# A graph kernel: second heads, relation messages and the first sum's listed steps put in another order

## The chip, the cores and the metric

One core of a Trainium2 chip runs the kernel as one launch. The metric is the device time of that launch in microseconds (us).

## The reference

Four residual blocks over a graph of 3125 nodes with 64 features and 103125 edges, each on `h = max(layernorm(x), 0)`:

```python
x = x + segment_sum(h[src], dst)                                    # first sum
x = x + relu(segment_sum((h @ W[type])[src] * norm, dst))           # relations
x = x + propagate(h, edge_index)                                    # K = 3 products
x = x + attention(h)                                                # 5 layers, 2 heads
```

In an attention layer the score of an edge is `leaky_relu(x_i.att + (x_j + e).att)`, the weights are a softmax over the edges that share a target, and the outputs of the two heads are averaged.

## The kernel before

Edges are sorted on the device by target into 25 blocks of 128 nodes (`NB`). Of each block, most edges lie in 37 dense tiles ("cells"), and the rest in a list of **steps** of 10 x 128 edges. With this input there is one listed step a block. Every engine runs its own program, written out by hand; they meet at semaphores, so the order on an engine is the order of its code. The DMA queue SP likewise takes its loads and stores in order. A `drain` on VectorE (DVE) lets its program go on only when its pipeline is empty; `value_load` (L1777, `block_at`) fetches a number from SBUF into a register of the engine's program.

**First sum.** For a block `b`, DVE makes one-hot rows of its cells (`picked`, L1797), TensorE (PE) transposes them in 19 units (L972), ScalarE (ACT) casts each unit to `pick` (L1261) and PE multiplies with it (L984) into `bank[6]`. `added` puts that on `x` (L1807), after which PE may begin the next block's products. `picks_out` on SP stores `pick`, `parts` and `attrs` for later layers and loads the next cells. `listed` handles the block's step: SP loads `est` (L593), GpSimd (POOL) copies the indices (L795) and issues ten gathers (L781) into `rows`, DVE sums groups of five rows (L1826), PE adds them to `bank[7]` (L995) and `added` adds that to `x` (L1810). There is one `est` and one `rows` buffer, and POOL's next step waits for PE's sum of the last.

**Relations.** While a dense matrix is built for the third block (`dense_turn`, `related`), 62 chunks of 13 x 128 edges are taken in between, 86 windows (chunk and target block) in all: DVE makes `rel_norm` and `rel_msg` (L1913), PE adds 13 products to the kept sum (`sums`, L1055 and L1058), ACT keeps the sum (L1297).

**Attention.** Step `n` does the cells of block `n` and listed step `n`. DVE, in `step`: below_max (L2126), first head's product (`first_product`, L2040), targets (L2074), edge attributes (L2048), weights of the listed step (`weigh`, L2132), sum of the first head (`first_head`, L2030), scores of the next step (`scored_cells`, `score`, L2106), sum of the second head (`second_head`, L2059), adding of the listed rows (`add`, L2144), and the new maximum (`raise_max`, L2114 to L2122), on which PE's `maxima` and so the next step wait. The second head's products come from ACT: `weighed`, 38 instructions (L1344). PE, in a step: maxima, transposed one-hots, the last units of the next block's rows, the listed rows' sum (L1163), four units of the block after (L1141), and `across`, the transposes of the scores (L1108) that `raise_max` reads.

Of the kernel before, what the change touches and what calls it, by code (L numbers as in the profile page):

```python
# [15 lines left out]
K = 5  # L16
Q = 2
# [41 lines left out]
def gnn_kernel(nc, nodes, x_in, src_in, dst_in, type_in, norm_in, attr_in, attrT_in, w1_in, wcat_in,  # L59
# [47 lines left out]
    with ExitStack() as ctx:  # L107
# [167 lines left out]
        rel_msg = sb("rel_msg", [P, CH, FEAT])  # L275
        rel_norm = sb("rel_norm", [P, CH])
# [91 lines left out]
        s_est = sem("s_est")  # L368
# [14 lines left out]
        s_windows = sem("s_windows")  # L383
# [25 lines left out]
        s_z0 = sem("s_z0")  # L409
# [63 lines left out]
        pass0, pass3 = Pass("sum", 1), Pass("gat", 2)  # L473
# [63 lines left out]
        def _(sp):  # L537
# [59 lines left out]
            sp.wait_ge(s_z0, 1)  # L597
            load_cells(0, 0)

            def picks_out(b, p, last=False):  # L600
# [6 lines left out]
                first = of_block(sp, first_i, b, 0)  # L607
                end = of_block(sp, end_i, b, 1)
                with sp.Fori(first, end) as step:
                    sp.wait_ge(s_estP, step + 1)  # L610
                    sp.wait_ge(s_estD, step + 1)
                    load_step(step, 0, s_est)
# [5 lines left out]
                             ).then_inc(s_attrst[p], 16)  # L618

# [3 lines left out]
            picks_out(NB - 1, 0, last=True)  # L623

# [110 lines left out]
        def _(pool):  # L735
# [50 lines left out]
            pool.wait_ge(s_z0, 1)  # L786
            nc.gpsimd.iota(node_no, [[1, NBK * P]], base=0, channel_multiplier=0).then_inc(s_node_no, 1)
            pairsA = pairs_of(pool)
            steps0 = of_block(pool, end_i, NB - 1, 1)
            pool.wait_ge(s_tab0, 16)  # L790
            with pool.Fori(0, steps0) as step:
                pool.wait_ge(s_est, step * 16 + 16)
                pool.wait_ge(pass0.summed, step + 1)
                pool.sem_inc(aside, 1)
                nc.gpsimd.tensor_copy(at[0][:], est[0][:, :, C_SRC]).then_inc(pass0.idx, 1)  # L795
                pool.wait_ge(pass0.idx, step + 1)
                pool.sem_inc(s_estP, 1)
                for t in range(SLOTS):
                    gather(table0, rows[0], FEAT, at[0], t, pass0.landed[0])
# [43 lines left out]
        def _(pe):  # L843
# [19 lines left out]
            pe.wait_ge(s_windows, 1)  # L863
# [100 lines left out]
            def turned(b, p):  # L964
                for u in range(UNITS + 2):
                    if u < UNITS:
# [9 lines left out]
                    if u >= 2:  # L976
# [5 lines left out]
                        for n in range(v * UNIT, min((v + 1) * UNIT, NH)):  # L982
# [5 lines left out]
                nc.tensor.matmul(bank[7][:, 0:FEAT], identb[:], zerosb[:, 0:FEAT], start=True, stop=False,  # L988
                                 skip_group_check=True)
                first = of_block(pe, first_i, b, 0)  # L990
                end = of_block(pe, end_i, b, 1)
                with pe.Fori(first, end) as step:
                    pe.wait_ge(pass0.hot, step + 1)
                    for q in range(Q):
                        mm = nc.tensor.matmul(bank[7][:, 0:FEAT], hot[0][:, q, :], rsum[:, q, :],  # L995
                                              start=False, stop=False, skip_group_check=True)
                    mm.then_inc(pass0.summed, 1)

            pe.wait_ge(s_z0, 1)
            whole(pe, turned)  # L1000
# [48 lines left out]
            def sums(chunk, k, i):  # L1049

                lo, hi, off = windows_of(pe, chunk)
                with pe.Fori(lo, hi) as b:
                    pe.wait_ge(m_msg, b + off + 1)
# [159 lines left out]
        def _(act):  # L1213

            act.sem_inc(s_locTc, 2)
            act.wait_ge(s_windows, 1)
# [76 lines left out]
            def kept_sums(chunk, k, i):  # L1293
                lo, hi, off = windows_of(act, chunk)
                with act.Fori(lo, hi) as b:
                    act.wait_ge(m_sum, b + off + 1)
                    nc.scalar.copy(rel_sum[:, bass.ds(b * FEAT, FEAT)], bank[7][:, 0:FEAT]).then_inc(m_kept, 1)  # L1297
# [94 lines left out]
        def _(dve):  # L1392
# [6 lines left out]
            for credit, amount in ((s_pick, UNITS), (s_turned, UNITS), (s_packed, 1), (s_kept, 3), (s_sumE, 2), (s_pickst[0], 16),  # L1399
                                   (s_pickst[1], 16), (s_attrst[0], 32), (s_attrst[1], 32), (e_partfree, 2), (s_sumfree, 1),  # L1400
                                   (s_estP, 1), (s_estD, 1), (m_used, PER_TURN), (m_msg, BASE), (m_sum, BASE), (m_kept, BASE), (s_dinit[1], 1), (s_ranked, 2),
# [3 lines left out]
            dve.sem_inc(pass0.summed, 1)  # L1405
# [115 lines left out]
            dve.sem_inc(s_windows, 1)  # L1521
# [265 lines left out]
            dve.sem_inc(s_z0, 1)  # L1787
# [13 lines left out]
            def added(b):  # L1801

                end = of_block(dve, end_i, b, 1)
                xb = x[:, bass.ds(b, 1), :].rearrange("p a c -> p (a c)")
                dve.wait_ge(s_sumE, b + 3)
                for part in range(3):
                    V.tensor_tensor(xb, xb, bank[6][:, (2 - part) * FEAT:(3 - part) * FEAT], ALU.add)  # L1807
                    dve.drain()
                dve.wait_ge(pass0.summed, end + 1)
                V.tensor_tensor(xb, xb, bank[7][:, 0:FEAT], ALU.add).then_inc(s_sumfree, 1)  # L1810

            def listed(b):

                first = of_block(dve, first_i, b, 0)
                end = of_block(dve, end_i, b, 1)
                with dve.Fori(first, end) as step:
                    dve.wait_ge(s_est, step * 16 + 16)
                    dve.wait_ge(pass0.summed, step + 1)
                    V.tensor_copy(row_loc[:, bass.ds(step * Q, Q)],
                                  est[0][:].rearrange("p (q k) w -> p q k w", k=K)[:, :, 0, C_LOCAL])  # L1820
                    V.tensor_copy(srcL[:, bass.ds(step * SLOTS, SLOTS)], est[0][:, :, C_SRC])
                    dve.drain()
                    dve.sem_inc(s_estD, 1)
                    one_hots(step, 0)
                    dve.wait_ge(pass0.landed[0], step * (16 * SLOTS) + 16 * SLOTS)
                    V.tensor_reduce(rsum[:], rows[0][:, :, 0:FEAT].rearrange("p (q k) c -> p q c k", k=K), AX_X, ALU.add)  # L1826
                    dve.drain()
                    dve.sem_inc(pass0.hot, 1)

            def cells_of(b, p, first=False):  # L1830
                dve.wait_ge(s_ebuf[p], b * 8 + (16 - 8 * p))
                picked(b, p, range(0, 6))
                if not first:
                    added(b - 1)
                picked(b, p, range(6, UNITS))
                listed(b)

            cells_of(0, 0, first=True)
            whole(dve, cells_of, first=1)
            added(NB - 1)  # L1840
            dve.drain()
# [55 lines left out]
            def messages(chunk, k, i):  # L1897
                t = bass.ds(chunk * CH, CH)
                lo, hi, off = windows_of(dve, chunk)
                if k == 0:  # L1900

                    dve.wait_ge(m_sum, lo + off)
# [4 lines left out]
                with dve.Fori(lo, hi) as b:  # L1907
                    V.scalar_tensor_tensor(rel_norm[:], column(0)[:, t], iota_row[:, bass.ds(b, 1)], column(1)[:, t],
                                           ALU.is_equal, ALU.mult)
                    dve.drain()  # L1910

                    dve.wait_ge(m_sum, b + off)
                    V.tensor_tensor(rel_msg[:], relrows[k], wide(rel_norm[:], FEAT), ALU.mult)  # L1913
                    dve.drain()
                    dve.sem_inc(m_msg, 1)
# [56 lines left out]
            with dve.Fori(0, LAYERS) as l:  # L1972
# [178 lines left out]
                def step(i, p, cells_too):  # L2151
# [10 lines left out]
                    blk, next_blk = block_at(n), block_at(n + 1)  # L2162
                    targets(next_blk)
                    if cells_too:
                        attributes_cells(n, p)
                    dve.wait_ge(g_ex, ahead)
                    weigh(p)
# [5 lines left out]
                    if cells_too:  # L2173
# [118 lines left out]
```

## Time and profile before

| | us |
|---|---|
| three runs, median (lowest to highest) | 7518.73 (7516.91 to 7524.33) |
| the profiled execution, its own time | 7527.22 |
| its span in the trace | 7525.5 |
| busy: PE, DVE, POOL, ACT | 4718.4, 4438.6, 3451.5, 2623.1 |

The span runs from the first instruction to the last; 1.7 us of the profiled execution lie around it. A busy share is an average over stages with different limits, so each stage is read by itself: the pace of its loop, then which wait ends last there.

### The profile page before, as it was taken

The numbers are of one execution on the slowest core, as the hardware profiler recorded it, in microseconds if no ns is written. First come the engines' busy times: TensorE is split into PE (matmuls) and PEld (weight loads), VectorE is DVE, ScalarE is ACT, GpSimd is POOL, SyncE is SP. The second block draws the span as 40 slices with busy tenths as digits, with TensorE's granted clock in tenths as the row PEclk, the third lists the DMA queues.
The fourth block names the chain that finished last, engine by engine and source line by source line (L and its number), as shares of the span: only waits on it lengthen the run. The fifth ranks groups of instructions, "written<-read, shape, count | busy, mean of one in ns | idle before, by whom it ended". The sixth has DMA issues, their size and how long they took to land.

```text
span 7525.5 us, 170276 instructions
## 1 busy us (share of the span) xinstructions
PE 4718.4 (63%) x54765; PEld 4191.3 (56%) x54844; DVE 4438.6 (59%) x11145; ACT 2623.1 (35%) x9051; POOL 3451.5 (46%) x3472
## 2 busy tenths in 40 slices
PE   4555554456567777877554666666566656656666
PEld 3444444455525665656454665566566656656665
DVE  4555554444424444444316887688678868876886
ACT  1111111144420000000002665466356636663664
POOL 4777776744407766665002443344244424442442
PEclk6555556677757666666787776777677767776776
DMA  5111111155523222221344333333333333333333
GB/s 200 23 23 23 23 23 22 28 112 112 117 101 89 79 68 77 66 80 55 127 165 110 87 86 63 72 87 87 47 87 87 81 57 85 86 62 79 87 87 38
DMA packets 524391, 581.03 MB, mean 77 GB/s; under 512 B 333405, under 2 KB 404754, under 8 KB 501810
## 3 DMA queue, kind: packets, MB, share of 16 engines
q1 hardware_dynamic: 416434, 483.69, 21.4%
q0 software_dynamic: 107776, 95.21, 10.0%
q8 instruction: 78, 1.28, 0.1%
q14 instruction: 103, 0.84, 0.0%
HBM read 427.12 MB, written 151.50 MB: 77 GB/s over the span
## 4 chain that ended last, share of the span: by engine, by line
PE 29%; ACT 20%; DVE 16%; issue 10%; POOL 10%; DMA 7%; DVEq 5%; SPq 2%; ACTq 0%; POOLq 0%
ACT room L1344 14%; PE bank L1058 6%; POOL cells L761 6%; DVE acc L2059 5%; PE bank L1141 5%; PE bank L1039 4%; ACT rel_more L1361 4%; POOL rows L781 2%; DMA room<-dense 2%; DMA rows<-table,at 2%; PE bank L1069 1%; PE bank L1199 1%; PE bank L1011 1%; POOL sortedA L761 1%; DVE rel_msg L1913 1%
## 5 line engine op out<-in xcount | busy, mean ns | idle before, releaser
L781 POOL DMA_INDIRECT rows<-table,at x1600 | 1559.5, 975 | 2712.1 <-ACT at L1318 1375.0
L1141 PE MATMUL bank<-zp,pick 128*128 128x66 bf16 x27375 | 1062.1, 205 | 233.3 <-ACT room L1333 151.3
L1141 PEld LDWEIGHTS bank<-zp,pick 128*128 128x128 fp8e4 x27375 | 1044.0, 106 | 285.1 <-issue 277.2
L1344 ACT ACTIVATE room<-room,exE 128x64 f32<-128x64 f32 x4750 | 1154.8, 395 | 17.3 <-DVEq L2060 17.3
L761 POOL DMA_INDIRECT cells<-chunkA,chunk_at x806 | 842.1, 1045 | 393.1 <-issue 293.4
L1163 PE MATMUL bank<-rel_more,hot 128*128 128x162 f32 x2600 | 650.9, 437 | 261.8 <-ACT rel_more L1361 247.5
L1163 PEld LDWEIGHTS bank<-rel_more,hot 128*128 128x128 f32 x2600 | 616.7, 300 | 269.5 <-issue 250.9
L2059 DVE TENSOR_REDUCE acc<-room 128x3078 f32 (+1 forms) x125 | 419.8, 3358 | 126.5 <-ACT room L1344 125.4
L2030 DVE TENSOR_TENSOR room<-room 128x1539 f32<-128x1539 f32 x625 | 470.2, 752 | 39.4
L1115 PE MATMUL bank<-newmax,edge_y 128*128 128x2 f32 x540 | 121.0, 328 | 530.6 <-DVEq L2120 530.6
L1115 PEld LDWEIGHTS bank<-newmax,edge_y 128*128 128x128 f32 x540 | 109.5, 284 | 562.7 <-DVEq L2120 562.7
L781 POOL DMA_INDIRECT tbl<-table,rel_at x338 | 352.2, 1042 | 116.2 <-issue 95.1
L1333 ACT COPY room<-bank 128x462 f32<-128x462 f32 x750 | 330.7, 504 | 171.2 <-PE bank L1141 171.2
L1889 DVE TENSOR_SCALAR acc<-h,srcL 128x1664 bf16<-128x1664 int16 (+1 forms) x500 | 309.7, 671 | 134.5 <-PE bank L1039 125.0
L781 POOL DMA_INDIRECT rel_more<-table,rel_at x312 | 332.0, 1064 | 107.1 <-issue 87.8
L1039 PE MATMUL bank<-acc,hotb 128*128 128x512 bf16 (+1 forms) x1700 | 339.2, 355 | 36.8 <-DVE acc L1889 35.5
L1261 ACT CAST pick<-bank 128x512 fp8e4<-128x512 f32 (+1 forms) x475 | 253.6, 571 | 305.1 <-PE bank L972 303.7
L1221 ACT CAST acc<-bank 128x512 bf16<-128x512 f32 x248 | 125.5, 506 | 643.9 <-PE bank L872 643.8
L2040 DVE TENSOR_TENSOR room<-room,exE 128x2432 f32<-128x2432 f32 x125 | 336.7, 2694 | 1.2
L1361 ACT ACTIVATE rel_more<-rows,ex 128x64 f32<-128x64 f32 x1300 | 324.4, 337 | 0.0
L1058 PE MATMUL bank<-rel_msg,edge_y 128*128 128x64 f32 x1456 | 322.2, 421 | 0.0
L1058 PEld LDWEIGHTS bank<-rel_msg,edge_y 128*128 128x128 f32 x1456 | 317.3, 333 | 0.0
(374 smaller groups left out, 9096.7 us busy)
## 6 DMA issues: line engine op xcount, KB each, us to landing
pick<-picks SPq DMA_DIRECT2D x150, 1168.0 KB, 6.4
room<-dense SPq DMA_DIRECT2D x75, 800.0 KB, 4.3
attrE<-attrs SPq DMA_DIRECT2D x125, 314.5 KB, 2.8
picks<-pick SPq DMA_DIRECT2D x25, 1168.0 KB, 4.7
rows<-table,at POOLq DMA_INDIRECT x1600
est<-sortedA SPq DMA_DIRECT2D x165, 150.0 KB, 2.6
dense<-room SPq DMA_DIRECT2D x25, 832.0 KB, 3.6
dense<-room SPq DMA_DIRECT2D x25, 768.0 KB, 3.7
```

What stands on the lines that cost most here:

```text
L761: nc.gpsimd.indirect_dma_start(table, bass.IndirectOffsetOnAxis(ap=chunk_at[c][:, t:t + 1], axis=0), chunkA[c][:, t, :], None).then_inc(pu ...
L781: nc.gpsimd.indirect_dma_start(buffer[:, t, 0:width], None, table, bass.IndirectOffsetOnAxis(ap=index[:, t:t + 1], axis=0)).then_inc(lande ...
L1039: mm = nc.tensor.matmul(bank[base_bank + n][:, 0:z - a], hotb[:, j // K, :], in_src[j % NSRC][:, a:z], start=False, stop=False, skip_group ...
L1058: mm = nc.tensor.matmul(bank[7][:, 0:FEAT], rel_hot[k % 2][:, t, :], rel_msg[:, t, :], start=False, stop=(t == CH - 1), skip_group_check=True)
L1141: mm = nc.tensor.matmul(unit_at[p][u][:, k * GW:(k + 1) * GW], pick[p][:, n, :], zp[:, t // RANKS * GROUP + half, part * GW:(part + 1) * G ...
L1163: mm = nc.tensor.matmul(list_at[p], hot[p][:, q, :], val[:, q * K + j, :, :].rearrange("p h c -> p (h c)"), start=(q + j == 0), stop=(q == ...
L1333: nc.scalar.copy(rowsE[p][:, lo:hi, :].rearrange("p t c -> p (t c)"), unit_at[p][u][:, 0:(hi - lo) * GW]).then_inc(e_kept, 1)
L1344: ins = nc.scalar.activation(inner[:, 0:FEAT, t], rowsE[p][:, t, 0:FEAT], ACT.Copy, scale=exE[p][:, t * HEADS + 1:t * HEADS + 2])
L1361: ins = nc.scalar.activation(val[:, t, 1, 0:FEAT], rows[p][:, t, 0:FEAT], ACT.Copy, scale=ex[:, t * HEADS + 1:t * HEADS + 2])
L2030: V.tensor_tensor(v[:, 0:n, :], v[:, 0:n, :], v[:, n:2 * n, :], ALU.add)
L2040: V.tensor_tensor(valE[:, 0, :, 0:FEAT], rowsE[p][:, :, 0:FEAT], wide(exv[:, :, 0], FEAT), ALU.mult).then_inc(e_val0, 1)
L2059: V.tensor_reduce(second, inner, AX_X, ALU.add)
```

## The change

Three places are altered.

1. **First sum.** `est` and `rows` are used in two buffers; POOL waits for the sum of rows two steps back (`pass0.hot`) and not for PE's sum. Step `n` is listed behind block `n`'s picks as before, but PE sums it within the next block's units (`listed_sum`, ahead of unit 6) and DVE adds it behind the next block's picks (`listed_added`). Two steps, 24 and 25, follow the last block; the second of them is new.
2. **Relations.** `rel_msg` is made in 7 and 6 parts of the 13; PE starts on the first while DVE makes the second, and each part is free again when PE has summed that part. PE adds the kept sum before it waits for messages.
3. **Attention.** Step `n` no longer sums its second head nor adds its listed rows at its end. `settled(n)` does both in step `n + 1`, behind `targets`; the attributes go behind `weigh`.

```diff
-            with pool.Fori(0, steps0) as step:
-                pool.wait_ge(s_est, step * 16 + 16)
-                pool.wait_ge(pass0.summed, step + 1)
+            with pool.Fori(0, pairsA) as i:
+                for p in range(2):
+                    n = i * 2 + p
+                    pool.wait_ge(s_est[p], i * 16 + 16)
+                    pool.wait_ge(pass0.hot, n + 1)
...
+            def listed_sum(n, p):
+                pe.wait_ge(pass0.hot, n + 3)
+                for q in range(Q):
+                    mm = nc.tensor.matmul(bank[7][:, 0:FEAT], hot[p][:, q, :], rsum[:, q, :],
+                                          start=(q == 0), stop=(q == Q - 1))
+                mm.then_inc(pass0.summed, 1)
+
-            def turned(b, p):
+            def turned(b, p, first=False):
                 for u in range(UNITS + 2):
+                    if u == 6 and not first:
+                        listed_sum(b - 1, 1 - p)
...
-                    for t in range(CH):
-                        mm = nc.tensor.matmul(bank[7][:, 0:FEAT], rel_hot[k % 2][:, t, :], rel_msg[:, t, :],
-                                              start=False, stop=(t == CH - 1), skip_group_check=True)
-                    mm.then_inc(m_sum, 1)
+                    for part, (t0, t1) in enumerate(MSG_PARTS):
+                        pe.wait_ge(m_msg, (b + off) * 2 + (part + 1))
+                        for t in range(t0, t1):
+                            mm = nc.tensor.matmul(bank[7][:, 0:FEAT], rel_hot[k % 2][:, t, :], rel_msg[:, t, :],
+                                                  start=False, stop=(t == CH - 1), skip_group_check=True)
+                        mm.then_inc(m_sum, 1)
...
+                def settled(n, p):
+
+                    second_head(n, p)
+                    dve.drain()
+                    add(block_at(n), l * pairsA * 2 + n, first + n + 1, p)
...
                     targets(next_blk)
+                    if settle:
+                        settle()
+                    dve.wait_ge(g_ex, ahead)
+                    weigh(p)
                     if cells_too:
                         attributes_cells(n, p)
```

DVE at the end of an attention step, where the step's scores (`edge_y`) are handed to PE. Before:

```order
L2106 SCALAR_TENSOR_TENSOR edge_y<-hot,row_max,far 128x128 x4
L2058 REGISTER_ALU
L2059 ISA
L2059 TENSOR_REDUCE acc<-room 128x81
L2141 ISA
L2144 ISA
L2144 SCALAR_TENSOR_TENSOR acc<-acc,keep,bank 128x81
L2144 ISA
L2144 SCALAR_TENSOR_TENSOR acc<-acc,keep,bank 128x81
L2113 ISA
L2114 TENSOR_REDUCE gmax<-bank 128x2
```

Changed, the same place:

```order
L2132 TENSOR_REDUCE row_max<-alpha 128x4
L2137 SCALAR_TENSOR_TENSOR edge_y<-hot,row_max,far 128x128 x4
L2144 ISA
L2145 TENSOR_REDUCE gmax<-bank 128x2
L2148 REGISTER_ALU
```

Nothing is left between the scores and the maximum over their transposes (`gmax`). The moved work now stands early in the next step, behind `tgt_q`, with a load of the block's number of its own (`block_i`) behind the second head's sum:

```order
L2105 COPY tgt_q<-a_tgt 128x2
L2089 REGISTER_ALU
L2090 ISA
L2090 TENSOR_REDUCE acc<-room 128x81
L1793 ISA
L1793 TENSOR_LOAD block_i
L1793 ISA x2
L2172 ISA
L2175 ISA
L2175 SCALAR_TENSOR_TENSOR acc<-acc,keep,bank 128x81
```

Before, that number was loaded beside the next block's, ahead of `tgt_q`, while the first head's product ran.

PE in the first sum, at the listed step (`rsum`). Before it stood at the end of a block, behind two loads of step numbers:

```order
L506 TENSOR_LOAD end_i
L506 ISA x2
L992 UNCONDITIONAL_BRANCH
L992 ISA
L995 MATMUL bank<-rsum,hot 128x64 x2
L992 REGISTER_ALU
L992 COMPARE_AND_BRANCH
```

Changed, it stands among the next block's units:

```order
L1006 MATMUL bank<-zp,pick 128x192 x4
L978 REGISTER_ALU
L980 MATMUL bank<-rsum,hot 128x64 x2
L989 REGISTER_ALU
L994 MATMUL bank<-identb,room 128x128 x4
L1000 REGISTER_ALU
```

No block's units wait any longer for its own predecessor's gathers at their beginning.

## Rows read from the trace of the kernel before

**Rows 1.** Busy time by stage, the first sum: PE, PEld, DVE, ACT, POOL; clock, DMA share, GB/s.
```profile
1497.00:2109.00 612.00, 355.88 (x3775) 329.16 (x3775) 254.71 (x1151) 281.16 (x526) 247.79 (x277) 0.71 0.53 116
```

**Rows 2.** Groups of instructions, first sum: count, busy us, mean ns, idle before and its releaser.
```profile
L1826 DVE TENSOR_REDUCE rsum<-rows 128x128 f32<-128x640 f32 x25 | 31.7, 1269 | 319.4 <-DMA rows<-table,at 319.4
L781 POOL DMA_INDIRECT rows<-table,at x250 | 238.7, 955 | 95.3 <-issue 76.4 <-POOL at L795 18.9
```

**Rows 3.** One line's instructions: the first sum's row sums, first and last start.
```profile
L1826 DVE TENSOR_REDUCE rsum<-rows x25: 1267/1268/1279, 1528.3 to 2105.0; 128x128 f32<-128x640 f32 x25
```

**Rows 4.** Timeline of DVE, first sum: start us, us, what, idle before and its releaser.
```profile
1673.32 1.27 DVE L1826 TENSOR_REDUCE rsum<-rows 128x128 f32<-128x640 f32 x1 [18.70 <-DMA rows<-table,at]
1679.01 5.01 DVE L1797 TENSOR_SCALAR room<-h,room 128x256 bf16<-128x256 int16 x25
1691.69 1.27 DVE L1826 TENSOR_REDUCE rsum<-rows 128x128 f32<-128x640 f32 x1 [6.91 <-DMA rows<-table,at]
```

**Rows 5.** Timeline of POOL, beside those picks.
```profile
1683.41 1.07 POOL L781 DMA_INDIRECT rows<-table,at  x1 [0.30 <-issue]
```

**Rows 6.** Timeline of ACT, the casts of the same block.
```profile
1683.46 6.84 ACT L1261 CAST pick<-bank 128x512 fp8e4<-128x512 f32 x13 [0.16 <-PE bank L972]
```

**Rows 7.** Waits in the relations: us in total, times, longest.
```profile
PE bank L1055 <- DVEq L1914: 261.0, 86, 7.5
...
DVE rel_msg L1913 <- PE bank L1058: 196.4, 61, 5.7
```

**Rows 8.** Timelines of PE and ACT, two windows of the relations that follow each other.
```profile
2733.89 5.75 PE L1058 MATMUL bank<-rel_msg,edge_y 128*128 128x64 f32 x26
2739.78 0.21 ACT L1297 COPY room<-bank 128x64 f32 x1 [7.26 <-PE bank L1058]
2740.89 0.69 PE L1055 MATMUL bank<-room,ident 128*128 x2 [1.25 <-DVEq L1914]
```

**Rows 9.** Busy time and granted clock of a stretch within those windows; columns as Rows 1.
```profile
2733.00:2741.00 8.00, 6.34 (x29) 6.17 (x29) 3.29 (x4) 0.21 (x1) 5.52 (x5) 0.50 0.09 17
```

**Rows 10.** Waits in the attention layers.
```profile
DVE acc L2059 <- ACT room L1344: 125.4, 114, 1.3
```

**Rows 11.** Timeline of DVE, the end of an attention step.
```profile
4352.60 1.14 DVE L2106 SCALAR_TENSOR_TENSOR edge_y<-hot,row_max,far 128x128 f32<-128x128 f32 x4
4354.73 3.36 DVE L2059 TENSOR_REDUCE acc<-room 128x3078 f32 x1 [0.99 <-ACT room L1344]
4358.45 0.51 DVE L2144 SCALAR_TENSOR_TENSOR acc<-acc,keep,bank 128x81 f32 x2 [0.36 <-issue]
4359.12 0.69 DVE L2114 TENSOR_REDUCE gmax<-bank 128x2 f32<-128x512 f32 x1 [0.16 <-issue]
```

**Rows 12.** Timeline of PE, the same step.
```profile
4345.49 4.55 PE L1163 MATMUL bank<-rel_more,hot 128*128 128x162 f32 x20 [2.04 <-ACT rel_more L1361]
4349.88 5.46 PE L1141 MATMUL bank<-zp,pick 128*128 128x66 bf16 x168
4355.18 0.63 PE L1108 MATMUL bank<-ident,edge_y 128*128 128x128 f32 x4
```

**Rows 13.** Timelines of DVE and PE, a layer's first scores, with nothing in between.
```profile
4068.91 1.14 DVE L2106 SCALAR_TENSOR_TENSOR edge_y<-hot,row_max,far 128x128 f32<-128x128 f32 x4
4069.58 1.21 PE L1108 MATMUL bank<-ident,edge_y 128*128 128x128 f32 x4 [7.97 <-DVE edge_y L2106]
4070.83 0.69 DVE L2114 TENSOR_REDUCE gmax<-bank 128x2 f32<-128x512 f32 x1 [0.78 <-PE bank L1108]
```

**Rows 14.** Loads of block numbers: DVE's program (ns min/median/max), and a step without cells.
```profile
L1777 DVEq TENSOR_LOAD <-block_i x265: 297/309/325, 4058.1 to 7468.9; - x133
...
4660.99 0.17 DVE L2074 COPY tgt_q<-a_tgt 128x2 f32 x1 [1.40 <-issue]
```

**Rows 15.** Timeline of PE, the slowest listed sum and units.
```profile
4070.58 7.62 PE L1141 MATMUL bank<-zp,pick 128*128 128x66 bf16 x168
...
4673.81 5.77 PE L1163 MATMUL bank<-rel_more,hot 128*128 128x162 f32 x20 [0.42 <-DVEq L2135]
```

More of the change, by code:

```diff
@@ L618, in picks_out @@
                              ).then_inc(s_attrst[p], 16)
+                if not last:
+                    load_est(b + 2, p)
             with sp.Fori(0, (NB - 1) // 2) as i:
@@ L987, in turned @@
                 mm.then_inc(s_sumE, 1)
[L988 to L1000, printed above, removed]
+            pe.wait_ge(s_t0, 2)
+            turned(0, 0, first=True)
+            whole(pe, turned, first=1)
+            with pe.Fori(0, pairsA - NB // 2) as i:
+                for p in range(2):
+                    listed_sum(i * 2 + (NB - 1 + p), p)
             pe.wait_ge(s_w1, 80)
@@ L1806, in added @@
                 for part in range(3):
[L1807 to L1828, printed above, removed]
@@ L1830, in cells_of, with listed_added @@
-            def cells_of(b, p, first=False):
+                    add = V.tensor_tensor(xb, xb, bank[6][:, (2 - part) * FEAT:(3 - part) * FEAT], ALU.add)
+                    if part < 2:
+                        dve.drain()
+                add.then_inc(s_sumfree, 1)
+            def listed_added(n):
+                xb = x[:, bass.ds(block_at(n), 1), :].rearrange("p a c -> p (a c)")
+                dve.wait_ge(pass0.summed, n + 1)
+                V.tensor_tensor(xb, xb, bank[7][:, 0:FEAT], ALU.add)
@@ new lines, in listed @@
+            def listed(n, p, i):
+                dve.wait_ge(s_est[p], i * 16 + 16)
+                V.tensor_copy(row_loc[:, bass.ds(n * Q, Q)],
+                              est[p][:].rearrange("p (q k) w -> p q k w", k=K)[:, :, 0, C_LOCAL])
+                V.tensor_copy(srcL[:, bass.ds(n * SLOTS, SLOTS)], est[p][:, :, C_SRC])
+                dve.drain()
+                dve.sem_inc(s_estD, 1)
+                one_hots(n, p)
+                dve.wait_ge(pass0.landed[p], i * (16 * SLOTS) + 16 * SLOTS)
+                V.tensor_reduce(rsum[:], rows[p][:, :, 0:FEAT].rearrange("p (q k) c -> p q c k", k=K), AX_X, ALU.add)
+                dve.drain()
+                dve.sem_inc(pass0.hot, 1)
@@ new lines, in _ @@
+            listed(0, 0, 0)
+            with dve.Fori(0, NB // 2 - 1) as i:
+                cells_of(i * 2 + 1, 1)
+                listed(i * 2 + 1, 1, i)
+                cells_of(i * 2 + 2, 0)
+                listed(i * 2 + 2, 0, i + 1)
+            cells_of(NB - 2, 1)
+            listed(NB - 2, 1, NB // 2 - 1)
+            cells_of(NB - 1, 0)
+            added(NB - 1)
+            with dve.Fori(0, pairsA - NB // 2) as i:
+                for p in range(2):
+                    n = i * 2 + (NB - 1 + p)
+                    listed(n, p, i + NB // 2)
+                    dve.drain()
+                    listed_added(n)
@@ L2172, in step @@
                     score(ahead, 1 - p, turn, est_turn)
[L2173 to L2176 removed]
+                    if not cells_too:
+                        add(block_at(n), l * pairsA * 2 + n, ahead, p)
                     raise_max(next_blk, ahead, 1 - p)
@@ L2185, in _ @@
                 raise_max(blk, first, 0)
-                with dve.Fori(0, NB // 2) as i:
-                    for p in range(2):
-                        step(i, p, True)
+                step(0, 0, True)
+                with dve.Fori(0, NB // 2 - 1) as i:
+                    step(i, 1, True, lambda: settled(i * 2, 0))
+                    step(i + 1, 0, True, lambda: settled(i * 2 + 1, 1))
+                step(NB // 2 - 1, 1, True, lambda: settled(NB - 3, 0))
                 first_product(NB - 1, 0)
+                dve.wait_ge(g_maxe, first + NB)
+                settled(NB - 2, 1)
                 attributes_cells(NB - 1, 0)
```

87 lines of the change are left out of this document (43 added, 44 removed).

## The prediction

> **What bounds it now.** I read the busy time by stage first, then in each of the three altered stages the pace of its loop, and last the wait that ends latest there. In the first sum no engine is near full: PE 356 of 612 us, DVE 255, and the DMA engines 0.53 of the time [rows 1]. The groups by line show where the rest goes: DVE stands 319.4 us before its 25 row sums, waiting for gathered rows [rows 2]. The row sums start from 1528.3 to 2105.0, so a block takes (2105.0 - 1528.3) / 24 = 24.0 us [rows 3]. The timeline shows the reason: 18.70 us of idling before one row sum, 6.91 before the next [rows 4]. A step's `est`, its indices and its ten gathers run one behind the other, and only after the last step has been summed. In the relations the waits tell it: PE stands 261.0 us before its 86 windows, and DVE 196.4 us in 61 of them before it may overwrite the messages that PE is reading [rows 7]. The timeline of two windows shows 1.25 us of idle PE between them [rows 8]. In the attention layers DVE waits 125.4 us, in 114 of 120 steps, for ACT's 38 products of the second head [rows 10]; the rest of a step it works without a pause.
>
> **First sum.** The chain of `est`, indices, gathers and row sum now has two buffers, so it may take two blocks' time. What remains as a floor for a block: the DMA engines, 0.53 x 612 / 25 = 13.0 us [rows 1]; POOL, (238.7 + 95.3) / 25 = 13.4 us for ten gathers with the gaps before them [rows 2]; ACT's 19 casts, 19 x 6.84 / 13 = 10.0 us [rows 6]. As a ceiling I take 18.4 us, the distance of two row sums where `est` came early (1691.69 - 1673.32) [rows 4]. I choose 15.5: it is nearest POOL's 13.4, and 2 us above it because the transfers would then fill 13.0 / 15.5 = 84% of the DMA engines' time, so that `est` and gathers land later than now. That saves 24 x (24.0 - 15.5) = 205 us. Behind the last block two steps run alone, the second of them new: per step the row sum of 1.27 us [rows 3] and about 3 for copies, PE's sum, a load and an add, an estimate; 9 us together. Net **-196 us**, between -245 (13.4) and -125 (18.4). SP issues `est` now ahead of the next cells, and the cells later by that; they have nearly a block's time left. PE's sum of the step moves into the next block's units; it is as long as before.
>
> **Relations.** Of two windows in a row, PE now waits only until ACT has kept the sum. The kept sum's copy starts at 2739.78, that is 0.14 us after the products' end (2733.89 + 5.75), takes 0.21, and needs a hand-over back of about 0.1: 0.45 in place of 1.25 [rows 8]. 61 x 0.8 = 49 us. The other 25 windows stand behind dense work; each waits (261.0 - 61 x 1.25) / 25 = 7.4 us [rows 7, 8]. There PE's product with the kept sum, some 0.5 us, moves ahead of the wait, and the first part of the messages is ready about 0.45 us sooner, an estimate: half of what the 1.25 holds besides the hand-over. 25 x 0.95 = 24 us. Together **-72 us**; bounds -50 (hand-overs of 0.3) and -85. DVE's second part and the chunk's next one-hots lie beside PE's 5.75 us [rows 8].
>
> **Attention.** In 23 steps of each layer, 115 in all, the end of the step loses the wait, 125.4 / 120 = 1.05 us [rows 10], and gets two costs. First, the block's number is loaded behind a drain, where nothing runs on DVE; before, the load lay beside the first head's product. A load itself has a median of 309 ns; two of them with their checks made a gap of 1.40 us beside an instruction of 0.17 [rows 14]. So it costs 0.31 to 0.79; I take 0.7, nearest the pair, which is the same code. Second, the maximum over the transposed scores follows the scores directly. Second head and add (3.36 and 0.51 us) had covered PE's transposes; the maximum then came 0.16 us behind the add [rows 11]. At a layer's start nothing covers them, and it comes 4070.83 - 4070.05 = 0.78 us behind the scores, with transposes of 1.21 us; in mid-layer they take 0.63 [rows 12, 13]. So 0.2 to 0.78 in place of 0.16; I take 0.5, since half of the 0.58 between the two lengths is saved. Third, 0.1 for the values of more waits, an estimate. Net per step -1.05 + 0.7 + 0.35 + 0.1 = +0.1; 115 x 0.1 = 12 us. Per layer, the first step loses second head, gap, add and gap (3.36 + 0.36 + 0.51 + 0.16 = 4.4) [rows 11] and pays 0.5, the work behind the last gets 4.4 + 0.7, and ACT may start the last block's second head only behind that of the block before, some 0.6: +1.8, five times 9. **+21 us**, between -70 (load 0.31, transposes nearly hidden) and +68 (0.79, 0.78). So the removed wait is, by my sum, paid back by what it had covered.
>
> What else moves: `weigh` comes about 3 us later, so `g_val` does, and with it PE's listed sum, which now waits 2.04 us for ACT [rows 12]; POOL's gathers and SP's `est` behind `g_val` have a step of slack. The attributes' buffer is released some 6 us later, and behind that wait SP's next `est` and `pick` loads queue; they are needed a step later.
>
> **Sum.** 7527.2 - 196 - 72 + 21 = 7280 for the profiled execution, which stands 8.5 us above the median of the runs: **7272 us** against 7518.7.
>
> **Rivals.**
> *Attention gains the whole wait.* If load and transposes cost nothing, 115 x 1.05 - 9 = 112 us are gained in place of 21 lost: 7139 us. For it: the wait is real in 114 steps. Against it: both costs have rows where nothing covers them [rows 13, 14].
> *The first sum is held by gathers.* POOL issues gathers beside DVE's picks in every block now. If picks blocked it for as long as they run, 37 x 5.01 / 25 = 7.4 us [rows 4] on 13.4 make 20.8 us a block: 7272 + 24 x 5.3 = 7400 us. Against it: a gather issued beside the picks took 1.07 us where the mean is 0.955 [rows 2, 5]. The Trainium skill (SBUF — State Buffer, "Who interferes with whom") has a rule that speaks for it: VectorE in certain modes and GpSimd lock each other out of a shared port for a whole instruction. By that rule the time would be this rival's; the row shows a tenth of a microsecond.
> *Slower: PE arrives late at the scores.* PE's units end at 4355.34, 1.6 us after the scores at 4353.74 [rows 11, 12], which hurts nobody while the second head follows. The settled work (4.4 + 0.7) delays the scores by 5.1 us, `weigh` lets PE's listed sum start some 2.5 later, so the units would end 5.1 - 2.5 - 1.6 = about 1 us before the scores. It decides if listed sum and units take over 1 us longer. With the slowest of each, 5.77 and 7.62 in place of 4.55 and 5.46 [rows 12, 15], they take 3.4 longer, and every step would be 2.3 longer: 120 x 2.3 = 276, 7548 us. Against it: PE has no more pauses than before, and the slow rows come from a layer's start and end.
> *The first sum's pipe does not form*, because another wait (cells, stores of `pick`) holds each block at 24 us: 7272 + 196 = 7468 us. Against it: DVE's 319 us wait for nothing but rows [rows 2].
> *PE's clock rises in the relations.* Through these windows the granted clock is 0.50, 1.2 of 2.4 GHz [rows 9]. If the shorter pauses brought it to the upper level, products of 5.75 us would take half: 86 x 2.9 = 249, 7023 us. Against it: it stays at 0.50 within 5.75 us of unbroken products. The Trainium skill (TensorE: Matmul & The Clock Gate, "What's actually happening") says that activity releases the throttle; by that rule this case would come, and no stretch of these rows shows it.
>
> **How the numbers follow.** Forecast 0.66, gathers hold 0.12, attention gains all 0.08, no pipe 0.05, slower 0.04, clock 0.03, anything else 0.02. The forecast's own terms reach from 7519 - 245 - 85 - 70 = 7119 to 7519 - 125 - 50 + 68 = 7412 if all lie at one end, which is unlikely; I take in the cases at 7139 and 7400: 7135 to 7410. A measurement of this kernel can tell about 0.2% from no change, 15 us. Only the slower case is above that, and between them lies next to nothing: faster 0.95, same 0.01, slower 0.04.
>
> **What would show it.** Right: the first sum lasts about 415 us, row sums 15 to 16 us apart with small idle before them; PE's windows in the relations 0.45 us apart; in the attention layers no wait for L1344's successor on DVE, but 0.5 us before the maximum named to PE's transposes, over 1 us before the adds, and a step as long as before. Wrong: row sums still above 18 us apart; a step of the layers shorter by 1 us (load or transposes hidden) or longer by 2 (PE's units end behind the scores).

## The result and the profile after

The changed kernel takes **7282.73 us** (median of four runs, 7277.95 to 7292.66) against 7517.82 us before (four runs): a ratio of 0.9687, 95% interval 0.9671 to 0.9704. The profiled execution took 7277.95 us, its span is 7276.2. I forecast 7272 us.

Four marks in each trace show where the time went: the first dense product (the end of the first sum), the last product of the relations, the layers' first scores and their last `drop`.

| stage (us) | before | after | difference | forecast |
|---|---|---|---|---|
| up to the first dense product | 2271.4 | 2066.8 | -204.6 | -196 |
| from there to the relations' last product | 1348.7 | 1266.5 | -82.2 | -72 |
| propagation, to the first scores | 448.8 | 446.7 | -2.1 | 0 |
| attention layers, to the last `drop` | 3414.1 | 3453.8 | +39.7 | +21 |

**First sum.** The busy time by stage, in the stretch of the loop (columns as [rows 1]), the row sums as one line's instructions, and POOL's timeline at one step:

```profile
1500.00:1900.00 400.00, 306.03 (x3750) 283.22 (x3750) 255.09 (x1154) 280.46 (x525) 257.21 (x286) 0.89 0.83 173
```

```profile
L1842 DVE TENSOR_REDUCE rsum<-rows x26: 1268/1291/1322, 1521.1 to 1900.4; 128x128 f32<-128x640 f32 x26
```

```profile
1720.50 1.01 POOL L792 DMA_INDIRECT rows<-table,at  x1 [0.30 <-issue]
1725.33 0.20 POOL L808 CAST at<-est 128x10 int32<-128x10 f32 x1 [3.82 <-DMA est<-sortedA]
1726.32 0.95 POOL L792 DMA_INDIRECT rows<-table,at  x1 [0.79 <-POOL at L808]
```

A row sum comes every (1900.4 - 1521.1) / 25 = 15.2 us where it was 24.0 [rows 3]; the DMA engines are at 0.83 where they were at 0.53 [rows 1]. PE's granted clock is 0.89 in this stretch where it was 0.71, and PE is busy for 306 us in place of 356 on about as many products; the forecast had no term for that, and what it is worth in time was not tried. DVE's idling before the row sums fell from 319.4 us [rows 2] to 105.6 in 25 of them. What is late next is `est` itself: here POOL stands 3.82 us before it can copy the indices.

**Relations.** PE's timeline, two windows that follow each other:

```profile
2501.27 0.68 PE L1070 MATMUL bank<-room,ident 128*128 x2 [0.50 <-ACT room L1314]
2501.75 5.75 PE L1075 MATMUL bank<-rel_msg,edge_y 128*128 128x64 f32 x26
2508.00 0.69 PE L1070 MATMUL bank<-room,ident 128*128 x2 [0.50 <-ACT room L1314]
2508.48 5.75 PE L1075 MATMUL bank<-rel_msg,tmp 128*128 128x64 f32 x26
```

The pause is 0.50 us and ends with ACT's kept sum; it was 1.25 and ended with DVE's messages [rows 8]. The products last 5.75 us as before.

**Attention.** DVE's waits over the whole trace (us in total, times, longest), and its timeline at a step's end and the beginning of the next, with PE's beside it:

```profile
DVE acc L2175 <- issue: 140.8, 120, 1.3
DVE gmax L2145 <- PE bank L1125: 78.2, 130, 3.0
DVE room L2079 <- issue: 31.6, 115, 0.3
DVE acc L2090 <- ACT room L1361: 4.6, 5, 0.9
```

```profile
4046.28 0.69 DVE L2145 TENSOR_REDUCE gmax<-bank 128x2 f32<-128x512 f32 x1 [0.53 <-PE bank L1125]
...
4051.75 3.35 DVE L2090 TENSOR_REDUCE acc<-room 128x3078 f32 x1
4056.37 0.51 DVE L2175 SCALAR_TENSOR_TENSOR acc<-acc,keep,bank 128x81 f32 x2 [1.27 <-issue]
...
4058.55 2.04 DVE L2079 TENSOR_TENSOR room<-attrE,exE 128x646 f32<-128x646 f32 x2 [0.27 <-issue]
```

```profile
4058.37 5.32 PE L1180 MATMUL bank<-rel_more,hot 128*128 128x162 f32 x20 [4.16 <-DVEq L2166]
4063.52 5.46 PE L1158 MATMUL bank<-zp,pick 128*128 128x66 bf16 x168
4069.54 0.96 PE L1125 MATMUL bank<-ident,edge_y 128*128 128x128 f32 x4 [0.56 <-DVE edge_y L2137]
```

The wait for ACT's second head is gone, 125.4 us [rows 10] to 4.6. In its place stand a gap before the adds (1.27 us here, 0.36 before [rows 11]), a wait for PE's transposes, and one not foreseen, 0.27 us before the attributes. In this step PE's units end at 4068.98 and its transposes still wait 0.56 us for the scores: PE isn't late. The longest wait before the maximum, 3.0 us, stands elsewhere: in the first step of each layer the maximum waits 1.1 to 3.0 us, because PE is still at its units there (see below).

### The profile page after: what moved, and what is told of

Its sections match the earlier page's. It is cut to its first block, busy times and chain, and to the rows that moved or that the text cites. A ratio compares the mean times of both kernels' runs of the same rounds, so it can differ in the third digit from the quotient of the medians.

```text
span 7276.2 us, 169718 instructions
## 1 busy us (share of the span) xinstructions
PE 4696.6 (65%) x54822; PEld 4122.0 (57%) x54823; DVE 4459.4 (61%) x11237; ACT 2636.1 (36%) x9051; POOL 3569.0 (49%) x3483
## 4 chain that ended last, share of the span: by engine, by line
DVE 28%; PE 25%; DVEq 14%; issue 12%; POOL 10%; DMA 6%; ACT 2%; SPq 2%; ACTq 0%; POOLq 0%
PE bank L1075 7%; POOL cells L772 6%; DVE room L2061 6%; DVE acc L2090 5%; PE bank L1055 5%; DVEq L2091 3%; POOL rows L792 3%; DMA room<-dense 2%; DVEq L2081 2%; DVEq L1793 2%; DVE edge_y L2137 2%; PE bank L1086 2%; DMA rows<-table,at 1%; PE bank L1216 1%; PE bank L1027 1%
## 5 line engine op out<-in xcount | busy, mean ns | idle before, releaser
L792 POOL DMA_INDIRECT rows<-table,at x1610 | 1678.5, 1043 | 2636.4 <-DVEq L2166 1201.0
L1180 PE MATMUL bank<-rel_more,hot 128*128 128x162 f32 x2600 | 681.4, 451 | 484.9 <-DVEq L2166 458.1
L1180 PEld LDWEIGHTS bank<-rel_more,hot 128*128 128x128 f32 x2600 | 644.9, 312 | 495.7 <-DVEq L2166 468.0
L1075 PE MATMUL bank<-rel_msg,edge_y 128*128 128x64 f32 x1456 | 323.6, 422 | 123.5 <-DVE rel_msg L1944 123.5
L1055 PE MATMUL bank<-acc,hotb 128*128 128x512 bf16 x1750 | 346.1, 356 | 30.6 <-DVE acc L1919 30.6
L1561 DVE SCALAR_TENSOR_TENSOR acc<-bank,key_c,after 128x128 bf16<-128x128 f32 x962 | 272.3, 347 | 73.4 <-PE bank L897 58.6
L892 PE MATMUL bank<-identb,key_p 128*128 128x128 bf16 x806 | 186.1, 301 | 196.5 <-DVE acc L1561 196.4
```

The lines of the kernel that those rows point to most:

```text
L792: nc.gpsimd.indirect_dma_start(buffer[:, t, 0:width], None, table, bass.IndirectOffsetOnAxis(ap=index[:, t:t + 1], axis=0)).then_inc(lande ...
L1055: mm = nc.tensor.matmul(bank[base_bank + n][:, 0:z - a], hotb[:, j // K, :], in_src[j % NSRC][:, a:z], start=False, stop=False, skip_group ...
L1180: mm = nc.tensor.matmul(list_at[p], hot[p][:, q, :], val[:, q * K + j, :, :].rearrange("p h c -> p (h c)"), start=(q + j == 0), stop=(q == ...
```

## The experiments

Each ran four times beside the kernel before on the same chip; ratios are to that. Stage lengths are of the profiled execution.

### Each part by itself

Three kernels have one part of the change each, on the kernel before; the fourth has the first two, so the layers' code is that of before. `sum_only` ran a second time as `sum_again`.

> The first sum's part alone, on the kernel before. Theory: the parts are independent, and this one gives what the stage marks of the two traces differ by there, about 202 us less: 7518 - 202 = 7316 us, the first sum's row sums 15 us apart. Rival: a share of that gain depends on the other parts (the relations or the layers start in another clock or with other transfers under way); then this stage is again 202 us shorter, but later stages give some of it back, and the time is above 7330.

> The relations' part alone, on the kernel before. Theory: about 82 us less by the stage marks: 7518 - 82 = 7436 us, with PE's pause between two windows of one chunk at 0.45 us or less in place of 1.25. Rival: some of the 82 us came from the first sum's other program, which leaves gathers and stores in another state when the relations begin; then this kernel gains under 60 us (above 7458).

> The attention layers' part alone, on the kernel before. Theory: the 40 us by which the layers became longer come from DVE's program itself (the load of the block's number, the uncovered transposes, the gap before the attributes, ACT's wait at a layer's end): 7518 + 40 = 7558 us, between 7545 and 7570. Rival: the layers became longer because the earlier stages left PE and DMA otherwise, and the moved second head is worth what its wait was, so that this kernel is level or faster than before, 7398 to 7520 us.

> The changed kernel with the attention layers' part undone. Theory: 7283 - 40 = 7243 us, faster than either kernel, and the layers as long as before. Rival: the layers are longer for another reason than their part; then this kernel is level with the changed one, 7275 to 7290, or slower.

> The same kernel as sum_only once more, to see whether the 13 us by which it stood above its expectation belong to it. In its trace the first sum is as short as in the changed kernel, and the propagation, which no part touches, took 472 us in place of 456. Theory: that length comes with this kernel's timing, and comes again: 7324 to 7335 us with a propagation of 468 to 475. Rival: it is chance of one chip or one run; then 7310 to 7320 us and 452 to 460.

| | median us | ratio (95% interval) | to first dense product | relations | propagation | layers |
|---|---|---|---|---|---|---|
| sum_only | 7329.31 | 0.9749 (0.9732 to 0.9765) | 2066.5 | 1348.9 | 464.0 | 3409.1 |
| sum_again | 7331.64 | 0.9749 (0.9732 to 0.9765) | 2064.4 | 1348.8 | 464.1 | 3406.7 |
| relations_only | 7439.24 | 0.9898 (0.9882 to 0.9915) | 2270.1 | 1266.4 | 445.9 | 3401.7 |
| attention_only | 7566.51 | 1.0066 (1.0049 to 1.0082) | 2272.5 | 1346.1 | 455.2 | 3452.4 |
| old_attention | 7239.58 | 0.9632 (0.9616 to 0.9648) | 2072.1 | 1265.8 | 448.5 | 3402.7 |

Each part does by itself what the stage marks said: the first sum and the relations come out within 6 us in whichever kernel they stand, and the layers are as long in `attention_only` as in the changed kernel. The rival of `attention_only` fell: the loss is the layers' own. `old_attention` beats the changed kernel, so the third part was better left out as it stands. Of these only `sum_only` missed, by 13 us, and its second run has the same excess: the propagation, which nothing touched, is 464 us there twice, against 449 before. (The expectation of `sum_again` counts that stage from 8 us further ahead: 472 and 456.) So the time that came is about that of the rival, 7330 us: the first sum's own gain is whole, and a later stage gives some of it back.

The waits of `old_attention` beside those of the changed kernel price the layers' loss, since the first two parts are the same. First three waits of `old_attention`, then all idling before the maximum, in `old_attention` and in the changed kernel:

```profile
DVE acc L2090 <- ACT room L1361: 126.9, 115, 1.3
...
DVE acc L2175 <- issue: 47.9, 120, 0.4
...
DVE gmax L2145 <- issue: 19.8, 123, 0.2
```

```profile
L2145 DVE TENSOR_REDUCE gmax<-bank 128x2 f32<-128x512 f32 x135 | 93.4, 692 | 25.8 <-issue 19.8 <-PE bank L1125 6.0
L2145 DVE TENSOR_REDUCE gmax<-bank 128x2 f32<-128x512 f32 x135 | 93.4, 692 | 80.9 <-PE bank L1125 78.2 <-issue 2.6
```

Over the 115 steps that got the moved work, DVE's mean idling in a step changes by -1.10 us before the second head (1.10 to 0.00), +0.78 before the adds (0.40 to 1.18), +0.38 before the maximum (0.16 to 0.54) and +0.28 before the attributes (0.00 to 0.28). That adds up to +0.34; smaller pauses elsewhere in the step get 0.20 shorter, and DVE's instructions take 0.13 more. So a step is +0.27 longer: from one maximum to the next it lasts 23.96 us in the mean, against 23.69.

That is 115 x 0.27 = 31 of the 3453.8 - 3402.7 = 51 us by which the layers are longer. The other 20 lie at the layers' edges. The first step of a layer gets only 2.95 us shorter, although a whole second head and add leave it: nothing delays its scores, PE is still at its units when they are ready, and the maximum waits 1.98 us in the mean of the five layers where it waited 0.16. The last block's step gets 5.65 us longer, the step without cells behind it 0.27. Together these are 5 x 2.97 = 15 us, and 5 us lie between the layers, where kernels with the same layers differ by 2 us a layer.

### The load behind the drain

```diff
-                    next_blk = block_at(n + 1)
+                    last_blk = block_at(last_n) if settle else None
+                    next_blk = block_at(n + 1)
                     targets(next_blk)
                     if settle:
-                        settle()
+                        settle(last_n, 1 - p, last_blk)
```

> The changed kernel, with the block's number for the settled rows loaded beside the next block's, ahead of the targets and under the first head's product, as before. Theory: the load behind the drain is what makes the gap before the adds 1.17 us in place of 0.40; the gap returns to 0.4 and 115 steps get 0.75 us shorter: 7283 - 86 = 7197 us. Rival: the gap is the drain and the two waits (for the kept weights and for PE's listed sum), which stay; then 7275 to 7290 us with the gap still over 1 us.

Measured: 7204.53 us, ratio 0.9580 (0.9564 to 0.9596), layers 3369.7 us, which is 84.1 less than the changed kernel's. The wait before the adds, in this kernel:

```profile
DVE acc L2175 <- issue: 55.4, 120, 0.6
```

It fell by 85 us, so the load behind the drain was nearly the whole of that gap's growth of 93 us: 0.71 us a step. Beside the next block's load, under the first head's product of 2.69 us, it costs at most what is left of the growth, 7.5 us in 120 times.

### The uncovered transposes

On `number_early`, the last two adds of the first head's sum go behind the scores:

```diff
-                        first_head(n)
+                        odd = first_head(n)
                         scored_cells(n + 1, 1 - p)
                     score(ahead, 1 - p, turn, est_turn)
+                    if cells_too:
+                        first_head_end(n, odd)
```

> As number_early, and the last two adds of the first head's sum (0.24 us each) moved behind the scores, ahead of the wait for the maximum. Theory: DVE's wait for PE's transposes (78 us in 130 times, 0.6 each) is then covered by that work as the second head covered it before: about 0.45 us less in 120 steps, 54 us: 7143 us. Rival: PE's transposes come later too, since PE is still at its units when the scores arrive 0.6 us sooner; then the wait only changes its place, and the time is that of number_early, 7190 to 7205 us.

Measured: 7142.86 us, ratio 0.9502 (0.9486 to 0.9518), layers 3312.2 us, 57.5 less than in `number_early`. DVE's timeline of this kernel and its wait for the transposes:

```profile
4037.63 1.15 DVE L2143 SCALAR_TENSOR_TENSOR edge_y<-hot,row_max,far 128x128 f32<-128x128 f32 x4
4038.70 0.23 DVE L2067 TENSOR_TENSOR room<-room 128x81 f32<-128x81 f32 x1
4039.11 0.25 DVE L2069 TENSOR_TENSOR acc<-room 128x81 f32 x1 [0.18 <-issue]
4039.31 0.69 DVE L2151 TENSOR_REDUCE gmax<-bank 128x2 f32<-128x512 f32 x1
```

```profile
DVE gmax L2151 <- PE bank L1125: 17.0, 21, 2.4
```

The maximum still starts 0.53 us behind the end of the scores (38.78 to 39.31), but the two adds now run within that time. So PE was not late in these steps, and the rival is out. In each layer's first step it still is: the maximum waits 1.0 to 2.4 us there. Part of the gain is paid back before the next scores: where the two adds stood, DVE now idles 0.31 us in the mean in place of 0.03.

### `est` ahead of the stores, and gathers not ahead

`est_first` moves SP's load of `est` for the step after next from behind a block's three stores to ahead of them. `gathers_behind` lets POOL wait for the last step's row sum:

```diff
-                    pool.wait_ge(pass0.hot, n + 1)
+                    pool.wait_ge(pass0.hot, n + 2)
```

> The changed kernel, with SP issuing the next step's load of est ahead of a block's three stores in place of behind them. Theory: POOL's waits for est (36 us, 12 times) hold the first sum at 15 us a block; they go, the pace falls towards POOL's own 13.4 us, and 20 to 36 us are gained: 7247 to 7263 us. Rival: the pace is set by the DMA engines (busy 0.83 of the stage) or by PE and ACT; POOL then waits elsewhere as long, and the time stays within 7275 to 7290 us.

> The changed kernel, with POOL waiting for the last step's sum of rows instead of the one two steps back, so that est and the indices' load still run ahead but a step's gathers no longer do. Theory: the gain of the first sum has two parts; est no longer stands in the chain, and gathers overlap the block before. Without the second a block takes the gathers (13.4 us), their landing (about 2), the row sum (1.3) and the copy of indices with its hand-overs (1.0), some 17.7 us in place of 15.0: 7283 + 24 x 2.7 = 7348 us. Rival: est alone was the limit, gathers ahead are worth nothing, 7275 to 7295 us. Second rival: without gathers ahead the whole gain goes, above 7430 us.

`est_first` took 7257.26 us, ratio 0.9652 (0.9636 to 0.9668); its row sums are 14.04 us apart and the stage ends 28.4 us sooner. What is late next is a block's cells: DVE waits 44.2 us for them in 16 times, where it was 17.4 in 5. POOL's waits for `est` in its first sum, 36.4 us in 12 times in the changed kernel:

```profile
POOL at L808 <- DMA est<-sortedA: 4.9, 1, 4.9
```

`gathers_behind` took 7343.29 us, ratio 0.9756 (0.9740 to 0.9772); row sums 17.5 us apart. POOL then waits for DVE's row sum at every step:

```profile
POOL at L808 <- DVEq L1843: 100.3, 25, 7.4
```

So of the 24.0 us, `est` ahead (with PE's later sum) takes 6.5 away, the gathers ahead another 2.3, and the place of the load in SP's queue a further 1.1. What is left, 14.04, is 0.6 above the 13.4 that POOL needs for ten gathers.

### The messages in one part

`MSG_PARTS = ((0, CH),)`: the split is undone, and PE still adds the kept sum ahead of its wait.

> The changed kernel, with the relation messages made in one piece again; PE still adds the kept sum ahead of its wait for messages. Theory: the kept sum's product (0.48 us up to the next product) then lies within the wait for the messages, and of the 82 us this early product gives 86 x 0.48 = 41; the split gives the other half: 7283 + 41 = 7324 us. Rival: the split gives it all, since the wait for messages ends last either way, 7283 + 82 = 7365 us. Second rival: the early product gives it all, 7275 to 7290 us.

Measured: 7344.08 us, ratio 0.9755 (0.9739 to 0.9771). PE's timeline of this kernel:

```profile
2519.78 0.68 PE L1070 MATMUL bank<-room,ident 128*128 x2 [0.50 <-ACT room L1314]
2520.46 5.81 PE L1075 MATMUL bank<-rel_msg,edge_y 128*128 128x64 f32 x26
2526.77 0.68 PE L1070 MATMUL bank<-room,ident 128*128 x2 [0.50 <-ACT room L1314]
```

The relations take 1302.9 us: of the 82.2 us gained, 36.4 are the split's and 45.8 the early product's, about half each as the theory had it. A window lasts 2526.77 - 2519.78 = 6.99 us here and 6.73 with the split. The total can't decide between the expectation and its first rival, since 7344 lies midway between 7324 and 7365; the stage's own length does. The total went up by more than the stage did because the propagation was again longer (469.9 us), and the layers by 9 and the first sum by 8 us.

### All together

`combined` is `tail_behind` with `est_first`, and at a layer's end `second_head(NB - 2, 1)` ahead of the last block's first product. `far_ahead` also moves `foreign(n + 1)` between `weigh` and `attributes_cells`.

> As tail_behind, with est ahead of the stores (est_first), and at a layer's end the second head of the block before the last summed ahead of the last block's first product, so that ACT starts the last second head 2.7 us sooner. Theory: the gains add up: 7143 - 26 = 7117 us, and 0.9 us for each of five layers (DVE's wait for ACT there): 7113 us. Rival: they don't add up, because the propagation that follows takes back some of it, as it did after sum_only: 7120 to 7135 us.

> As combined, with the next step's two far rows (0.48 us) between the weights and the attributes. Theory: the pause of 0.27 us before the attributes is their wait for the attributes' load and is hidden behind an instruction that runs: 0.15 to 0.27 us in 115 steps, 17 to 31 us: 7082 to 7096 us. Rival: the pause belongs to the drain behind the weights and moves to the far rows, no difference, 7108 to 7118 us.

`combined` took 7114.90 us, ratio 0.9450 (0.9434 to 0.9466): the gains add up, within 2 us, although its propagation was 464.2 us. `far_ahead` took **7095.60 us**, ratio 0.9427 (0.9412 to 0.9443), the fastest of all. The intervals of the two meet, so the wait itself has to tell; in `combined` it is

```profile
DVE room L2082 <- issue: 31.6, 115, 0.3
```

and in `far_ahead` there is no such wait; DVE's timeline there has the attributes directly behind the far rows:

```profile
4027.77 0.48 DVE L2120 TENSOR_SCALAR far<-iota_row,row_loc 128x128 f32<-128x128 f32 x2
4028.17 2.03 DVE L2082 TENSOR_TENSOR room<-attrE,exE 128x646 f32<-128x646 f32 x2
```

The layers take 3288.1 us against 3304.7: 16.6 less, 0.14 a step, at the lower end of what was expected; of the 0.27, 0.12 comes back as a longer pause before the first head's sum. The totals' difference of 19 us is not this edit's alone: the propagation is 451.5 us here and 464.2 in `combined`, and the first sum ends 6.6 us later.

## Why the prediction was right, point by point

The forecast for the profiled execution, 7280 us, is 2 us from the measured 7277.95. That closeness is luck: by the stage marks the terms are off by -9, -10, -2 and +19 us, which cancel. The median is 11 us above the 7272 forecast for it, since I let the profiled execution stand 8.5 us above the median, and it stands 4.8 below.

**First sum, -196: measured -204.6 up to its end**, of which 2.5 us lie ahead of it (POOL's first instruction of the stage, the table of node numbers, starts at 1494.8 in place of 1497.3). Pace 15.2 against my 15.5, and POOL was the floor to look at: with `est` early the pace is 14.04 beside POOL's 13.4. I had seen that the transfers fill the DMA engines (84% forecast, 0.83 measured) and make `est` late; I had not seen that this delay could be had back by SP's order alone. The rival that gathers are held by DVE's picks is out: with both running in every block, a gather takes

```profile
L792 POOL DMA_INDIRECT rows<-table,at x260 | 251.8, 968 | 95.5 <-issue 75.5 <-POOL at L808 19.7 <-DMA est<-sortedA 0.3
```

968 ns in the mean, where it was 955 [rows 2]. The rule of the Trainium skill (SBUF — State Buffer, "Who interferes with whom") that VectorE and GpSimd lock each other out of a shared port would ask for 7.4 us a block by the prediction's working; these rows don't show it for this pair of instructions.

**Relations, -72: measured -82.2.** Both terms held. PE's waits in this stage of the changed kernel:

```profile
PE bank L1075 <- DVE rel_msg L1944: 123.5, 25, 6.1
PE bank L1070 <- issue: 38.4, 25, 1.7
PE bank L1070 <- ACT room L1314: 30.8, 61, 0.5
```

The 61 pauses were 61 x 1.25 = 76.2 us and are 30.8 (forecast 0.45 each, measured 0.50): 45 us, about the 49 forecast. The 25 first windows waited 261.0 - 76.2 = 184.8 us and now wait 38.4 + 123.5 = 161.9: 0.92 us each, where I had forecast 0.95. The other 14 us are a term that I did not have. The transposes of the dense work (`pick`, 1825 on PE), which stand behind the windows, became shorter; first all of them, before and changed, then one group of 39 behind a window:

```profile
L1030 PE MATMUL bank<-identb,pick 128*128 128x128 bf16 x1825 | 142.8, 252 | 0.0
L1046 PE MATMUL bank<-identb,pick 128*128 128x128 bf16 x1825 | 128.9, 238 | 0.0
```

```profile
2748.30 3.75 PE L1030 MATMUL bank<-identb,pick 128*128 128x128 bf16 x39
2515.41 3.03 PE L1046 MATMUL bank<-identb,pick 128*128 128x128 bf16 x39
```

During these groups the granted clock is 0.61 and 0.76 in the mean; in the stage it is 0.69 and 0.73. `one_part` bears this out: of the split's 36.4 us, 61 x (6.99 - 6.73) = 16 lie between windows, 134.6 - 123.5 = 11 in the first windows' wait for messages (0.44 each; I had estimated 0.45), and 136.7 - 128.9 = 8 in these transposes. So the rival of a rising clock came in part, and not where I had put it. The products stay as they were:

```profile
L1075 PE MATMUL bank<-rel_msg,tmp x780: 421/421/421, 2098.2 to 3333.3; 128*128 128x64 f32 x195
```

They still take 421 ns, and the granted clock in them is 0.50 (from 2508.5 to 2514.2), the lower level of 1.2 GHz; but behind the last of them PE comes sooner to the upper one. The rule of the Trainium skill (TensorE: Matmul & The Clock Gate, "What's actually happening") that activity releases the throttle gave nothing within the windows, with pauses of 0.50 us in place of 1.25; the shorter transposes behind them agree with it. Why the clock rises sooner there was not tried and stays open.

**Attention, +21: measured +39.7 beside the trace of before, +51 beside `old_attention`.** The two differ because the layers before are 3414 us in that one trace and 3402 to 3409 in four others with the same code. The mechanism held, that the removed wait is paid back by what it had covered, and the loss is one of sizes. In a step, the gap with the load was 0.7 and is 0.78 (0.71 of it the load, by `number_early`); the uncovered transposes were 0.35 and are 0.38. My "0.1 for the values of more waits, an estimate" is the term that failed most: it is the gap before the attributes, 0.28. With the smaller changes a step is +0.27 longer in place of +0.1: 31 us in place of 12. At the layers' edges it is 20 in place of 9. There the term that was mis-sized is a layer's first step: I let it pay 0.5 us before the maximum, and it pays 1.98. The step at a layer's end came as forecast, 5.65 us longer against 4.4 + 0.7 + 0.6. ACT's later start there is to be seen (10.20 us of idling before its last 38 products in the trace, 51.0 in five layers), but DVE waits only 4.6 us for it.

**The slower rival**, PE late at the scores, did not come in the steps that it is about: PE's listed sum became slower (5.32 us, 4.55 before [rows 12]), yet PE's units end in time. It came in the first step of each layer, which I had not asked about: no settled work delays the scores there. **That the pipe does not form** is out by the pace, and **that attention gains the whole wait** by the layers; but it was within reach: with the load and the transposes covered again, `tail_behind` has layers of 3312 us, 90 less than `old_attention`. That rival's premise, costs that can be hidden, was right for another order of the same work.

## What to carry to other kernels

When a wait is removed by moving the work in front of it, list what the moved work had covered (a register's load, another engine's transposes, a wait's own latency), and give each a cover of its own in the same edit: here that turned a loss of 51 us into a gain of 90. In a loop that waits for transferred data, set the pace by the longest chain that is still serial, then look at the order in the DMA queue: an urgent small load behind three stores cost 28 us. And split a change that mixes parts before judging it: two parts gained 287 us by the marks, the third lost. When the prices of single waits are added up, compare the sum with the length of a whole step as well: here the listed gaps made +0.34 us, and a step was +0.27 longer.

## What was not expected of the hardware

The propagation's code and data are the same in every kernel, and its length is not: 446 to 455 us in ten traces and 464 to 470 in four (`sum_only`, `sum_again`, `one_part`, `combined`). The busy time of that stage (columns as [rows 1]), first of the changed kernel, then of `sum_again`:

```profile
3326.00:3780.00 454.00, 232.16 (x5903) 216.74 (x5902) 136.64 (x126) 6.71 (x19) 12.90 (x13) 0.80 0.44 145
```

```profile
3406.00:3877.00 471.00, 243.89 (x5896) 229.17 (x5898) 136.92 (x124) 6.71 (x19) 12.52 (x13) 0.76 0.43 140
```

PE works 12 us longer on the same products, at a granted clock of 0.76 in place of 0.80. It came twice with the same kernel on different occasions, which speaks for the kernel and against chance; what in the stages ahead would decide it was not tried and stays open. A difference of 15 us (0.2%) in the whole of this kernel can therefore come from a stage that an edit doesn't touch.

A load of one number into a register behind a drain cost 0.71 us a step, while the load itself has a median of 309 ns [rows 14].

Shorter pauses in one kind of work made another kind faster: the transposes behind the windows of the relations take 129 us in place of 143, at a higher granted clock, though the windows' own products did not change. In `relations_only`, which changes nothing else, they take 125 us.
